# Causal attention in a four-layer kernel: the order of the turn of q, the late top rows and the turn of k on SyncE's queue

### Which function is being tuned?

```python
def _apply_rope(t, offset=0):
    ...
    rot = jnp.concatenate([-t2, t1], axis=-1)
    return t * cos + rot * sin

q = _apply_rope(split_heads(x @ Wq.T))
k = _apply_rope(split_heads(x @ Wk.T))
v = split_heads(x @ Wv.T)
scores = jnp.einsum('bhtd,bhsd->bhts', q, k) * scale
scores = jnp.where(causal, -jnp.inf, scores)
attn = jax.nn.softmax(scores, axis=-1)
out = jnp.einsum('bhts,bhsd->bhtd', attn, v)
return out.transpose(0, 2, 1, 3).reshape(B, T, 128) @ Wo.T
```

### What does the change do?

SyncE's program issues the turn of q ahead of the late top rows of the current sequence, and the turn of k behind them. Every wait, transfer and buffer is the same.

```diff
                 def step(s, u, slots=range(SLOTS)):
                     g, m = s + 2, s + 1
+                    if live(g):
+                        turn(g, 0)
                     if live(s):
                         load_top_row(s, 1, u)
                     if live(g):
-                        turn(g, 0)
                         turn(g, 1)
                     if live(g):
                         for part in range(PARTS):
```

### What does the profiler show before the change?

How to read it: one execution, slowest core, us unless ns; L and a number is a source line. 1 busy time by engine, 2 the same in 40 slices (tenths; PEclk the granted TensorE clock), 3 DMA queues, 4 the chain that set the end, 5 groups by cost and what they waited for, 6 DMA issues and landing times.

```text
span 1483.9 us, 32885 instructions
## 1 busy us (share of the span) xinstructions
PE 1302.5 (88%) x10596; PEld 787.8 (53%) x10596; DVE 1119.4 (75%) x3149; ACT 833.8 (56%) x1540; POOL 640.3 (43%) x954
## 2 busy tenths in 40 slices
PE   5998988697479999898989989998699999999997
PEld 3666666475234444444444444453366676766665
DVE  5899996576678888787888878893567777777763
ACT  3344443475147777677777767786354444444452
POOL 2445453475535555555555555544312232322221
PEclk9999999799669999899999999998799999999999
DMA  6000000000323333333233333310000000000000
GB/s 198 8 0 0 0 0 1 2 1 26 106 85 101 95 102 102 94 102 102 90 102 92 100 92 101 98 39 2 1 1 15 7 14 7 14 7 14 8 14 16
DMA packets 61273, 72.71 MB, mean 49 GB/s; under 512 B 5541, under 2 KB 50021, under 8 KB 61157
## 3 DMA queue, kind: packets, MB, share of 16 engines
q1 hardware_dynamic: 61156, 71.13, 16.3%
HBM read 32.77 MB, written 29.36 MB: 42 GB/s over the span
## 4 chain that ended last, share of the span: by engine, by line
PE 52%; issue 10%; ACT 6%; DVE 6%; POOL 5%; DMA 2%; SPq 1%; ACTq 0%; POOLq 0%; DVEq 0%
PE ps L1251 8%; PE ps L1197 5%; ACT att_e L1111 4%; PE ps L1735 4%; PE ps L1783 4%; PE ps L1773 4%; PE ps L1761 4%; PE ps L1671 3%; PE ps L1211 3%; PE ps L1684 2%; POOL att_prep L1041 2%; PE ps L1282 2%; PE ps L1664 2%; PE ps L699 1%; PE ps L1677 1%
## 5 line engine op out<-in xcount | busy, mean ns | idle before, releaser
L1111 ACT ACTIVATE att_e<-ps 128x512 f32<-128x512 f32 x640 | 348.8, 602 | 75.7 <-PE ps L1197 71.0
L1197 PE MATMUL ps<-att_stacks 50*128 50x384 bf16 (+3 forms) x1024 | 219.3, 312 | 60.2 <-ACT att_e L1111 41.1
L1070 POOL TENSOR_SCALAR_AFFINE_SELECT att_e<-att_e 128x512 f32<-128x512 f32 (+1 forms) x320 | 173.6, 545 | 222.5 <-ACT att_e L1111 219.4
L1211 PE MATMUL ps<-att_stacks 48*128 48x384 bf16 (+3 forms) x1024 | 216.1, 319 | 21.6 <-DMA att_stacks<-att_laid_out 13.2
L1251 PE MATMUL ps<-att_e,att_v 128*32 128x256 f32 (+2 forms) x2560 | 213.6, 407 | 8.2 <-POOL att_e L1070 5.8
L939 DVE TENSOR_REDUCE att_top<-ps 128x2 f32<-128x1024 f32 x128 | 155.0, 1215 | 40.5 <-PE ps L1231 40.3
L1197 PEld LDWEIGHTS ps<-att_stacks 50*128 50x128 bf16 x1024 | 69.5, 96 | 209.2 <-ACT att_e L1111 120.9
L941 DVE TENSOR_REDUCE att_top<-ps 128x2 f32<-128x768 f32 x128 | 121.4, 948 | 11.1 <-PE ps L1231 8.5
L1445 DVE TENSOR_REDUCE moe_top<-ps 128x1 f32<-128x512 f32 x128 | 84.4, 681 | 13.2 <-PE ps L1664 13.0
L1231 PEld LDWEIGHTS ps<-att_future_bf 64*128 64x128 bf16 x1280 | 76.9, 100 | 29.4 <-issue 8.1
L1231 PE MATMUL ps<-att_future_bf 64*128 64x128 bf16 (+1 forms) x1280 | 86.5, 213 | 0.0
(11 more groups left out here) (197 smaller groups left out, 2936.7 us busy)
## 6 DMA issues: line engine op xcount, KB each, us to landing
att_stacks<-att_laid_out SPq DMA_DIRECT2D x128, 192.0 KB
att_laid_out<-att_prep SPq DMA_DIRECT2D x32, 384.0 KB, 2.9
att_prep<-att_prep SPq DMA_DIRECT2D x64, 128.0 KB, 2.4
att_laid_out<-att_prep SPq DMA_DIRECT2D x32, 256.0 KB, 2.9
x<-in_x SPq DMA_DIRECT2D x16, 256.0 KB, 2.9
att_laid_out<-att_prep SPq DMA_DIRECT2D x32, 128.0 KB, 2.7
out<-x SPq DMA_DIRECT2D x16, 256.0 KB, 2.3
att_stacks<-att_top_row SPq DMA_DIRECT2D x64, 8.0 KB
```

The source lines that it names most:

```text
L1070: nc.gpsimd.affine_select(blocks, blocks, pattern, ALU.is_ge, 0.0, 0, -1).then_inc(causal_ok, 1)
L1111: nc.scalar.activation(e[:, j, i * N:i * N + N], ps[:, BK_SCORE + i, :], ACT.Exp, scale=DH ** -0.5).then_inc(exp_ok, 1)
L1197: last = nc.tensor.matmul(ps[:, BK_SCORE + i, c:c + N - tile * P], k_stack[rows, u, pair, tile * P:tile * P + P], q_stack[rows, u, pair, t ...
L1211: nc.tensor.matmul(top_bank(n, i)[:, c:c + (qt + 1) * P], q_stack[rows, u, head // 2, qt * P:qt * P + P], k_stack[rows, u, head // 2, 0:(q ...
```

### What were the times without the change?

| what | before |
|---|---|
| time, median of 3 runs | 1495.38 us (1490.93 to 1495.87) |
| time of the profiled execution | 1485.61 us |
| span of the profiled execution | 1483.9 us |
| TensorE matmul (PE) busy | 1302.5 us, 88% |
| VectorE (DVE) busy | 1119.4 us, 75% |
| ScalarE (ACT) busy | 833.8 us, 56% |
| GpSimd (POOL) busy | 640.3 us, 43% |
| mean granted TensorE clock, share of full speed | 0.948 |
| granted clock from 380 to 1000 us | 0.93 |

### What happened to the run time?

New time over old: 0.9665, so faster.

| | before | after |
|---|---|---|
| time, median | 1495.62 us (1490.93 to 1498.21, 4 runs) | 1445.15 us (1444.05 to 1447.67, 4 runs) |
| span of the profiled execution | 1483.9 us | 1444.3 us |
| mean granted TensorE clock, profiled execution | 0.948 | 0.952 |

The ratio is 0.9665, with a 95% interval of 0.9643 to 0.9686: the kernel is 3.4% faster, 50.5 us by the medians and 39.6 us by the two profiled spans.

The account below looks back on a forecast made before the run. TensorE and VectorE were taken as nearly full except for one shared stop per attention step, from SyncE's queue. Stop 38 to 42 us plus clock 5 to 10, less small returns, gave about 45: 1450 us, 1434 to 1463 in 8 of 10.

Parts of the forecast that it names:

- the whole stop at q: Attention steps: with q's turn issued first, its rotary sum ends near 634.3 us, before ScalarE's cast; 2.98 us stop goes.
- Its price, 38 to 42 us: Fourteen attention steps at 2.7 to 3.0 us each saved; a few microseconds may return as waits on VectorE or k's turn.
- nothing of k moves closer to its deadline: Attention steps: late rows are ready at 632.98 us either way, after q's turn has issued, so k loses no slack.
- The clock, 5 to 10 us: Behind stops in perhaps a third of the steps: 4 us at half clock costs about 2 us of work each.
- The sum, 45 us: Whole kernel: the stop's and clock's gains, less small returning waits, take 1495.4 us to 1450 us.
- The slower rival: Attention steps: late rows miss the second half's scores, k's turn inherits the stop, 1 us more per step; about 1509 us; slower 0.02.

Follow-up runs that it names:

- the second profile: The kernel before run again with its code unchanged: 1493.18 us median over 10 runs, ratio 0.9999; the execution profiled there took 1496.95 us.

### Why was the prediction right in the whole, and which of its terms were off?

The main cause of the gain is that SyncE no longer holds the turn of q behind ScalarE's copy of the late top rows and the issue of their two transfers. In the steps shown the turn went out 4.71 us after VectorE's sine product in the kernel before and 0.03 us after it in the changed one. ScalarE's waits for q's sum, 14 of about 3 us, 42.8 us in all, are gone, and with them idle time of TensorE: 26.9 to 30.8 us over these 14 steps, by two profiles of the kernel before. The rest of the difference, 8.8 us by one of the two profiles and 22.6 us by the other, is the same matmuls done at a higher granted clock, 0.96 where it was 0.94 and 0.90.

The run that shows the cause put only the wait for the copy back ahead of the turn. The stop returned, 23.8 us over the 14 steps, and the kernel took 1458.9 us where the change alone takes 1445.2. "DMA: Bandwidth & Descriptors" of the Trainium skill, in the section "Anatomy of one DMA — SWDGE (gpsimd) path", says that "any semaphore wait happens on the issuing sequencer before dispatch". What it says of GpSimd's path the trace shows on SyncE's queue too, where the turn stood 4.71 us behind the wait and the issue of other transfers.

Point by point:

- **That the whole stop at q goes.** Right: none of the 14 steps has it any more. In the step shown ScalarE reached the cast at 578.80 with the sum done at 577.42, so 1.4 us of slack were left; 1.6 had been forecast (634.3 to 635.9).
- **Its price, 38 to 42 us, with a few microseconds given back.** The first half was right, 42.8 us of waits; the giving back was mis-sized. The prediction held that nothing of k moves closer to its deadline. ScalarE's waits for k's sum rose from 9.5 us (5.9 in the second profile of the kernel before) to 19.8 us, 1.0 to 2.3 us in every step. In the changed step shown it is ready for k's cast at 585.35, and the sum of k, whose turn waits for VectorE's sine product until 581.97, ends at 586.52. That product ends 3.17 us after ScalarE's cast of q begins (581.97 - 578.80), where it was 2.48 us before (641.36 - 638.88): VectorE, which stood 2.60 us for q's sum just ahead of k's products, has no wait there any more and is busy with its other work until then. The net term is about 27 to 31 us, not about 40.
- **The clock, 5 to 10 us.** Mis-sized the other way. The prediction took 4 us at half clock behind perhaps a third of the stops, from one profile. In that profile the clock fell behind 6 of the 14 stops at q, and the term was 8.8 us; its mean clock was 0.948, where the median of 19 other executions is 0.936. In the second profile, at 0.932, the clock fell behind all 14, and the term was 22.6 us.
- **The sum, 45 us.** Measured 50.5. By the second profile, whose 1496.95 us is nearer to the median of 1495.62, some 10 us too much for the stop and some 15 us too little for the clock partly cancel. That the forecast of 1450 us came out close to 1445.15 is in part luck.
- **The slower rival, late rows that miss the second half's scores.** It did not come in this order: the rows went out at 576.00, as soon as their copy was done. That it was a real danger was shown by the run with the rows behind both turns: TensorE stood 2.35 us for them in each step, and the kernel took 1484.4 us.

What is shown of the clock is an association. Past the first 28 us of the stretch (0.51 in the changed kernel and in the second profile of the one before), every fall to 0.50 came behind a stop of TensorE, though not every stop had one. Orders with a long stop in most steps had the most falls and the lowest mean clock. The kernel before has 18 such stops of 2.3 to 3.2 us, 10 and 18 falls in its two profiles, and 0.932 to 0.945 in 19 executions. With the rows behind both turns there are 17 stops of 2.2 to 3.0 us, 15 falls, and 0.936 to 0.940. The changed kernel keeps five stops of 2.5 to 3.2 us and has five falls, one of them behind a stop of 1.2 us, and 0.951 to 0.955. With the wait alone put back, TensorE's stops at q are about 1 us in most steps; there are eight falls, three of them behind stops of 1.2 to 1.6 us, and the clock is 0.953 to 0.955 (0.947 in the profiled execution). No run changed the clock by itself. "TensorE: Matmul & The Clock Gate" of the Trainium skill, in Part 1, gives two states, 1.2 GHz when idle and 2.4 GHz when busy. The trace agrees: full windows show 1.00 or 0.50, and values between only where a window spans a change.

Left open in part: why ScalarE's waits for k now differ between steps (1.0 to 1.2 us in nine, 1.8 to 2.3 in five). In four of the five the issue of the two transfers of k's turn took 1.89 to 2.32 us, where it took 1.16 to 1.18 us in the other steps. What made it longer there is not shown.

### What carries over to other kernels?

On an engine that issues transfers strictly in order, each wait delays everything behind it. Order the queue by when each transfer's data are ready, and then look at the deadline of what is moved back: here 3.2 us of wait and 1.5 us of issue ahead of a ready transfer, in each of 14 steps, cost 3.4% of the time, and one place too far for the moved transfers gave nearly all of it back. When a stop is priced, look up which wait becomes the last one once it is gone, and compare several executions' granted clocks before one profile is taken as the base.

### What did the runs show of the hardware that was not expected?

Executions of one and the same kernel differ by 12 us (1487.0 to 1499.3 us) with the mean granted clock between 0.932 and 0.945, the slowest at the lowest. The time follows the clock closely but not fully, as executions at 0.935 and 0.936 lie up to 6 us apart. In the 14 attention steps the same matmuls took TensorE 477 us at a granted clock of 0.96, 483 and 486 at 0.94, 492 at 0.92 and 500 at 0.90.

The stop that was made by putting the late rows behind both turns cost more than its length: its 14 waits add up to 32.9 us, and the 14 steps took 37.8 us longer than in the changed kernel (546.89 - 509.07), 23.2 us of idle time and 14.6 us of slower matmuls.
